# Squares and the value bias move from GpSimd to VectorE; low-rank weights trade places with the second tile's queries

## The diff under test

VectorE now squares all of chunks 2 and 3 in two operations and adds them once; TensorE sums the four remaining blocks in four matmuls of 512 columns instead of four of 128. VectorE forms the value bias in one scaling and seven fused multiply-adds, after the bound check and the value weights. GpSimd keeps the low-rank split, behind the last keys. On VectorE the second tile's queries come ahead of the bound check. The beside steps move by one or more.

```diff
-    SQUARES_AT = {2: 8, 3: 17}
-    FOLD_AT = {1: 0, 2: 9, 3: 18}
-    KEYS_AT = {1: 4, 2: 13, 3: 21}
-    MOST_AT = 22
-    QUERIES_AT = {2: 27, 3: 28, 4: 52, 5: 53, 6: 77, 7: 78}
-    VO_AT, W_AT, SUM_BIAS_AT = 29, 34, 50
-    TAIL_AT = [54, 79, 102]
+    SQUARES_AT = {2: 9, 3: 18}
+    FOLD_AT = {1: 0, 2: 10, 3: 19}
+    KEYS_AT = {1: 5, 2: 14, 3: 23}
+    MOST_AT = 27
+    QUERIES_AT = {2: 25, 3: 26, 4: 53, 5: 54, 6: 78, 7: 79}
+    VO_AT, W_AT, SUM_BIAS_AT = 31, 35, 51
+    TAIL_AT = [55, 80, 103]
...
# gpsimd
-            for c in range(2, CHUNKS):
-
-                pool.wait_ge(x_in[c][0], 16)
-                pool.wait_ge(squares_used, c - 1)
-                pool.tensor_tensor(sq[:, 0:4, :], xt[:, c, 0:4, :], xt[:, c, 0:4, :], ALU.mult).then_inc(squared_pool, 1)
-
-
+
+            pool.wait_ge(keys_ready, CHUNKS)
             pool.wait_ge(lora_in, LORA_IN)
             pool.tensor_scalar(lora_sb[:, 1, :], lora_sb[:, 1, :], coef[:, :], LORA_SCALE, ALU.mult, ALU.mult).then_inc(lora_ready, 1)
...
-            pool.tensor_scalar(bv_part[:, :], wo_sb[:, 0, :], bv_sb[:, 0:1], None, ALU.mult).then_inc(bv_step, 1)
-            for a in range(1, KB):
-                pool.wait_ge(bv_step, 2 * a - 1)
-                pool.tensor_scalar(bv_one[:, :], wo_sb[:, a, :], bv_sb[:, a:a + 1], None, ALU.mult).then_inc(bv_step, 1)
-                pool.wait_ge(bv_step, 2 * a)
-                pool.tensor_tensor(bv_part[:, :], bv_part[:, :], bv_one[:, :], ALU.add).then_inc(bv_step, 1)
...
# tensor, add_squares
                 for i in range(4):
-                    last = nc.tensor.matmul(ps[32 * i:32 * i + 32, SHARED, bass.ts(i, P)], sq_sel[:, :], sq[:, 0, bass.ts(i, P)],
-                                            start=False, stop=True)
+                    last = nc.tensor.matmul(ps[32 * i:32 * i + 32, SHARED, :], sq_sel[:, :], sq[:, i, :], start=False, stop=True)
...
# vector
             def square_chunk(c):
 
+                dve.wait_ge(x_in[c][0], 16)
                 dve.wait_ge(x_in[c][1], 16)
                 dve.wait_ge(squares_used, c - 1)
                 ch = Chain()
-                ch.then(nc.vector.tensor_tensor(sq[:, 4:8, :], xt[:, c, 4:8, :], xt[:, c, 4:8, :], ALU.mult))
+                for half in range(2):
+                    blocks = slice(4 * half, 4 * half + 4)
+                    ch.put(nc.vector.tensor_tensor(sq[:, blocks, :], xt[:, c, blocks, :], xt[:, c, blocks, :], ALU.mult))
                 ch.end()
-                dve.wait_ge(squared_pool, c - 1)
-                ch = Chain()
-                ch.then(nc.vector.tensor_tensor(sq[:, 0:4, :], sq[:, 0:4, :], sq[:, 4:8, :], ALU.add))
-                ch.then(nc.vector.tensor_tensor(sq[:, 0:2, :], sq[:, 0:2, :], sq[:, 2:4, :], ALU.add))
-                ch.end()
-                nc.vector.tensor_tensor(sq[:, 0, :], sq[:, 0, :], sq[:, 1, :], ALU.add).then_inc(squares_added, 1)
+                nc.vector.tensor_tensor(sq[:, 0:4, :], sq[:, 0:4, :], sq[:, 4:8, :], ALU.add).then_inc(squares_added, 1)
...
+            def weigh_bias():
+
+                for part in wo_in:
+                    dve.wait_ge(part, 16)
+                nc.vector.tensor_scalar(bv_part[:, :], wo_sb[:, 0, :], bv_sb[:, 0:1], None, ALU.mult).then_inc(bv_step, 1)
+                for a in range(1, KB):
+                    dve.wait_ge(bv_step, a)
+                    nc.vector.scalar_tensor_tensor(out=bv_part[:, :], in0=wo_sb[:, a, :], scalar=bv_sb[:, a:a + 1], in1=bv_part[:, :],
+                                                   op0=ALU.mult, op1=ALU.add).then_inc(bv_step, 1)
+                dve.wait_ge(bv_step, KB)
...
                 chunk_latents(c)
                 move_keys(c)
-            value_weights()
             dve.wait_ge(q_read, 3)
-            judge()
             prepare_queries(1)
             for g in (2, 3):
                 move_queries(g, ("queries", g), 0)
+            judge()
+            value_weights()
+            weigh_bias()
             prepare_queries(2)
             projection_weights()
```

More of the change, by code:

```diff
@@ L99, in build_block @@
         USES += [("down", c), ("fold", c), ("keys", c)]
-    USES += [("top",), ("most",), ("tight",), ("queries", 2), ("queries", 3), ("vo", 0), ("vo", 1)]
+    USES += [("queries", 2), ("queries", 3), ("top",), ("most",), ("tight",), ("vo", 0), ("vo", 1)]
     USES += [("w", k) for k in range(2 * KB)]
@@ L184, in build_block @@
         bv_part = sb("bv_part", [P, D], F32)
-        bv_one = sb("bv_one", [P, D], F32)
         w_vo = sb("w_vo", [P, 2, D], F32R)
@@ L206, in build_block @@
         mean_ps, down_w = sem("mean_ps"), sem("down_w")
-        squared_act, squared_dve, squared_pool, squares_added, squares_used = (
-            sem(n) for n in ("squared_act", "squared_dve", "squared_pool", "squares_added", "squares_used"))
+        squared_act, squared_dve, squares_added, squares_used = (
+            sem(n) for n in ("squared_act", "squared_dve", "squares_added", "squares_used"))
         first_down, first_part, first_fold, first_turn = (sem(n) for n in ("first_down", "first_part", "first_fold", "first_turn"))
@@ L342, in _ @@
             pool.tensor_tensor(lora_low[:, :, :], lora_sb[:, :, :], lora_high[:, :, :].bitcast(F32), ALU.subtract).then_inc(lora_ready, 1)
-            pool.wait_ge(vo_in, VO_IN)
-            for half in wo_in:
-                pool.wait_ge(half, 16)
-            pool.tensor_scalar(bv_part[:, :], wo_sb[:, 0, :], bv_sb[:, 0:1], None, ALU.mult).then_inc(bv_step, 1)
-            for a in range(1, KB):
-                pool.wait_ge(bv_step, 2 * a - 1)
-                pool.tensor_scalar(bv_one[:, :], wo_sb[:, a, :], bv_sb[:, a:a + 1], None, ALU.mult).then_inc(bv_step, 1)
-                pool.wait_ge(bv_step, 2 * a)
-                pool.tensor_tensor(bv_part[:, :], bv_part[:, :], bv_one[:, :], ALU.add).then_inc(bv_step, 1)
             def add_biases(again):
@@ L599, in sum_bias @@
             def sum_bias(half):
-                pe.wait_ge(bv_step, 2 * KB - 1)
+                pe.wait_ge(bv_step, KB)
                 take_shared(("bias", half))
@@ L1059, in dense_weights @@
                 dve.sem_inc(shared_empty, 1)
-                dve.wait_ge(bv_step, max(1, 2 * kb))
                 split_two(w_eff[:, HIGH, kb, cols], w_eff[:, LOW, kb, cols], w_in_t[:, kb, cols])
```

## What the kernel has to compute

```python
def _L0_attn_ref(x, Wq_d, bq_d, W_qk, b_qk, Wkv_d, bkv_d, Wv_u, bv_u, Wo, bo):   # x: layernorm of (2, 2048, 1024)
    C_q = x @ Wq_d + bq_d                       # 12 latents
    C_kv = x @ Wkv_d + bkv_d                    # 4 latents
    q = (C_q @ W_qk + b_qk).reshape(b, s, 32, 4)
    scores = jnp.einsum('bqhd,bkd->bhqk', q, C_kv) / jnp.sqrt(4.0)
    attn = jax.nn.softmax(scores, axis=-1)
    V = (C_kv @ Wv_u + bv_u).reshape(b, s, 32, 32)
    out = jnp.einsum('bhqk,bkhd->bqhd', attn, V).reshape(b, s, 1024)
    return out @ Wo + bo

def _L0_ffn_ref(x, lora_A, lora_B, W, bias, lora_weights):
    h = jnp.einsum('bsd,nrd->nbsr', x, lora_A)
    lora_out = jnp.einsum('nbsr,nor->bso', h, lora_B * (2.0 * lora_weights)[:, None, None])
    return jnp.einsum('bsd,od->bso', x, W) + bias + lora_out

x = x + _L0_attn_ref(_layernorm(x), ...)
x = x + _L0_ffn_ref(_layernorm(x), ...)
```

## Where the time went without the edit

| What | Value |
|---|---|
| time, median of 3 runs | 373.15 us (373.0 to 375.59) |
| span of the profiled execution, slowest core | 369.3 us (the cores: 365.5 to 369.3) |
| TensorE matmuls, ScalarE, VectorE, GpSimd busy | 341.7, 263.5, 149.6, 78.1 us |
| 40 to 60 us: TensorE busy, granted clock | 13.75 us, 0.92 |
| 60 to 80 us | 19.25 us, 0.83 |
| 80 to 100 us | 14.79 us, 0.77 |
| 100 to 120 us | 19.33 us, 0.72 |
| 120 to 140 us | 19.79 us, 1.00 |
| 200 to 300 us | 99.94 of 100 us, 1.00 |
| queries of tile 1 on VectorE (GpSimd busy beside it) | 92.23 to 97.85 us |
| queries of tile 3 on VectorE (GpSimd idle) | 193.05 to 195.31 us |
| low-rank work on GpSimd | 49.41 to 57.11 us |
| value bias on GpSimd | 82.10 to 122.83 us |
| value weights laid out (`lv`) on VectorE | 80.81 us, 2.43 us long |

### Profiler output for the unedited kernel

The page is one execution under the profiler, slowest core; times in us unless marked ns, Lnnn a source line. Parts: engine busy times, 40 slices in busy tenths (PEclk is TensorE's granted clock), DMA queues, the critical chain, the costliest instruction groups (busy, mean ns, idle before and its releaser), DMA issues. The chain is left out here.

```text
span 369.3 us, 5744 instructions; the slowest of 8 cores (365.5 to 369.3 us)
## 1 busy us (share of the span) xinstructions
PE 341.7 (93%) x2186; PEld 118.3 (32%) x2186; DVE 149.6 (41%) x325; ACT 263.5 (71%) x275; POOL 78.1 (21%) x54
## 2 busy tenths in 40 slices
PE   7788984989699999999999999999999999999894
PEld 5252121121111333322233333223333233332673
DVE  4467788463663677752461002251001450000540
ACT  2359892795557888879997778998777997778010
POOL 3013091019999200009010000020000020000020
PEclk9998995896759999999999999999999999999998
DMA  7999980093000000000000000000000000000001
GB/s 186 321 345 347 315 302 20 0 340 116 0 3 0 2 0 2 0 2 1 3 0 2 28 2 28 2 1 2 28 3 28 2 1 2 28 2 28 2 2 61
DMA packets 5705, 23.59 MB, mean 64 GB/s; under 512 B 1049, under 2 KB 1194, under 8 KB 4778
## 3 DMA queue, kind: packets, MB, share of 16 engines
q1 hardware_dynamic: 5368, 23.09, 18.8%
q10 hardware_dynamic: 306, 0.08, 0.1%
HBM read 21.07 MB, written 2.10 MB: 63 GB/s over the span
## 5 line engine op out<-in xcount | busy, mean ns | idle before, releaser
L412 ACT ACTIVATE probs<-ps 128x1024 f32<-128x1024 f32 x256 | 251.4, 1033 | 65.5 <-PE ps L710 64.7
L726 PE MATMUL ps<-probs,c_wide 128*32 128x512 f32 x1024 | 143.6, 634 | 1.5 <-ACT probs L412 0.8
L710 PE MATMUL ps<-q_in,key_t 27*128 27x512 bf16 x512 | 93.3, 398 | 0.6 <-issue 0.3
L710 PEld LDWEIGHTS ps<-q_in,key_t 27*128 27x128 bf16 x512 | 23.0, 91 | 150.5 <-issue 147.1
L364 POOL TENSOR_TENSOR y<-y,ffn_bias 128x1024 f32<-128x1024 f32 x4 | 9.5, 2372 | 169.4 <-DVE yc L1102 116.3
L641 PE MATMUL ps<-w_eff,y_t 128*128 128x512 f32 x144 | 43.0, 420 | 0.0
L1133 DVE SCALAR_TENSOR_TENSOR y<-ps,y_stat,y 128x512 f32<-128x512 f32 x8 | 6.0, 750 | 90.2 <-PE ps L641 83.4
L726 PEld LDWEIGHTS ps<-probs,c_wide 128*32 128x32 f32 x1024 | 20.6, 110 | 33.4 <-issue 20.8
L641 PEld LDWEIGHTS ps<-w_eff,y_t 128*128 128x128 f32 x144 | 24.3, 188 | 11.3 <-issue 8.2
L351 POOL TENSOR_SCALAR bv_one<-wo_sb,bv_sb 128x1024 f32<-128x1024 f32 x7 | 20.1, 2872 | 0.7
L358 POOL TENSOR_TENSOR y<-y,attn_bias 128x1024 f32<-128x1024 f32 x4 | 9.3, 2373 | 43.1 <-DVE attn_bias L1047 43.1
(11 more groups left out here) (166 smaller groups left out, 252.2 us busy)
## 6 DMA issues: line engine op xcount, KB each, us to landing
xt<-x_t SPq DMA_DIRECT2D x6, 1024.0 KB, 17.6
w_in_t<-w_t SPq DMA_DIRECT2D x1, 4096.0 KB, 26.7
wo_sb<-wo SPq DMA_DIRECT2D x2, 2048.0 KB, 11.2
xt<-x_t SPq DMA_DIRECT2D x4, 512.0 KB, 8.2
y<-x_own SPq DMA_DIRECT2D x4, 512.0 KB, 11.1
out<-y SPq DMA_DIRECT2D x8, 256.0 KB, 2.0
attn_bias<-bo SPq DMA_DIRECT2D x1, 512.0 KB, 23.3
ffn_bias<-bias_ffn SPq DMA_DIRECT2D x1, 512.0 KB, 25.3
```

Source lines behind the costliest of these rows:

```text
L412: nc.scalar.activation(probs[:, step % PROBS, bass.ts(pair, 2 * N)], ps[:, bank:bank + 2, :].rearrange("p a n -> p (a n)"), ACT.Exp).then_ ...
L710: last = nc.tensor.matmul(ps[:, 2 * (i % SLOTS) + r % 2, :], key_t[rows, bass.ts(kt, P)], q_in[rows, 2 * p + hh, :], start=True, stop=True)
L726: last = nc.tensor.matmul(ps[32 * r:32 * r + 32, SUMS, :], c_wide[:, kt, at:at + 32], probs[:, n % PROBS, bass.ts(r, N)], start=(step % ST ...
```

## Expected

TensorE was taken to bound the kernel, busy without a gap from 120 us, with waits and half clock before. 15.5 us removed against 15 added nearly cancel; a shorter slow spell may leave 1 us: 372 us, range 365 to 377.

## On the chip

Change in run time: +2.2%.

| | before | after |
|---|---|---|
| time, median of the runs | 374.37 us (4 runs) | 382.06 us (4 runs) |
| ratio after / before | | 1.0218, 95% interval 1.0165 to 1.0272 |
| span of the profiled execution, slowest core | 369.3 us | 380.5 us |
| spans of the eight cores | 365.5 to 369.3 us | 373.8 to 380.5 us |

In some runs of any kernel one die is disturbed and some per cent slower: such runs stand in the medians given and not in the ratios (here one run of each kernel, 400.12 us before and 395.6 us after). By the ratio the change costs 8.1 us (0.0218 x 373.15). The page of the kernel after, core 0: the span, busy times, and slices of 9.5 us.

What follows compares the result with a forecast made beforehand.

Steps and rivals of the forecast that it cites:

- The early gain: Before the second tile's queries: TensorE's waits for chunk 2's keys and the largest latent go, with slow-clock spells, 15.5 us.
- the longer squares: TensorE's squares in two chunks: 0.65 us more in each.
- The bias ahead of the value weights: VectorE's bias, 9.4 us, delays the first eviction of the value weights: 8 us of TensorE wait, 3 us slow clock.
- The queries beside the low-rank split: Second tile's queries come some 8 us after the last keys, TensorE after 4: wait about 4 us, as before.
- The tail one step later: Tails beside the walk, after the change: the prediction has no term for their later step.
- strongest way to a slower kernel: Queries' wait grows, half clock lasts to the bias: some 5 us more, 378 us; slower by over 1% given 0.24.

## Review

### Why the prediction was wrong

It forecast 372 us, a small gain or none, with a range up to 377; the measured ratio is 1.0218, 8 us more than before. The main cause: three waits of TensorE for VectorE that the change makes or lengthens (8.9, 6.2 and 3.0 us), with spells of half clock behind them, outweigh the waits that it removes. Of the 9 us between forecast and outcome on the core that the forecast was made for, about 6 come from the third wait, which the forecast had at nothing. Taking them away one at a time lowered the ratio by 0.028 (the seven multiply-adds of the value bias left out: 0.9938), by 0.018 (GpSimd's low-rank split started behind the second tile's queries: 1.0034) and by 0.010 (the second tile's sums copied ahead of the tail's deviation: 1.0118), and all three together took it to 0.9631. The multiply-adds were left out and not moved, so the first of these kernels and the last do less than a complete one.

- **The early gain: right.** The 6.5 us wait for chunk 2's keys and the 1.9 us wait for the largest latent went, and the granted clock between 60 and 80 us rose from 0.83 to 1.00. The forecast put what is removed at 15.5 us and the longer squares at 1.3 us; just ahead of the second tile's queries the kernel after was 12.9 us ahead at the same step of the walk on core 5, and 11.4 us by the medians of the cores. The terms as written add up to 15.2 us removed and 14.8 us added rather than 15.5 and 15, which changes little.
- **The bias ahead of the value weights: right in mechanism and size.** VectorE forms the value bias ahead of emptying the first half of the value weights. Forecast: seven operations of 1.2 us, 8 us of wait and 3 us of slow clock. Measured: 1.285 us each, 8.9 us of wait, half clock from 118 to 126 us, 10.8 us of lead lost between steps 33 and 34 of the walk, and 11.3 us back at the start of the low-rank product when the multiply-adds were left out. It is the largest cost, but it was in the sum.
- **The queries beside the low-rank split: under-sized.** GpSimd's low-rank split now runs beside the second tile's queries, and the prediction took a wait of about 4 us and a slow spell no worse than before, so that nothing was added. The wait was 6.2 us on every core, against 3.3 before on core 5 and down to 0.6 us on another core. One VectorE operation of 0.29 us stood for 4.55 us until GpSimd's subtraction of 4.50 us ended. TensorE reached the queries step at 81.6 us, 4 us after the last keys, and they came at 87.8, about 10 after them, not 8. That VectorE and GpSimd hold each other up there is also what the Trainium skill has, in "SBUF — State Buffer", section "SBUF: two separate sides": a pair of ports is shared by the two, and where a VectorE operation reads two inputs from SBUF and GpSimd's reads SBUF too, the one that starts first keeps the pair for its whole instruction. The trace agrees: GpSimd's operation had started 0.10 us earlier, and VectorE's ended 0.15 us after it. The forecast's strongest way to a slower kernel was that this wait grows and the half clock behind it lasts through to the bias. The wait grew, but the granted clock was back at 1.00 from 100 to 112 us.
- **The tail one step later: the step that failed.** The change puts each tail one step later, and the prediction took that for nothing. The copy of the second tile's sums stands on VectorE behind the second transposed half of the first tail and behind the deviation, 4.5 us after that half's transposes in both kernels (187.90 to 192.44 us, then 194.39 to 198.93). The sums are wanted at a fixed step of the walk, and a transpose one step later leaves one step (2.8 us) less: the wait went from 0.2 to 3.0 us, with half clock from 200 to 208 us on core 0. Between steps 64 and 72 of the walk, where it falls, core 5 went from 1.1 to 7.4 us behind the kernel before. Taken out of the kernel after, this gave 5.4 us at the last scores; put alone into the kernel before, it cost 4.8 us there and 1.2% in the trace (the ratio of the timed runs is 1.0215, the medians of the same runs give 1.015, and this difference stays open).
- **One core's trace was read as the chip's.** On core 5 of the kernel before, the low-rank product started at 120.9 us, on the others between 111.1 and 119.2. The forecast gain was that of the latest core. Most of this spread is gone at the dense product (187.7 to 191.5): a core that came early split W while GpSimd's bias still ran and was slowed by it. On the earliest core VectorE operations of 0.43 and 0.69 us took 2.33 and 2.73 us there and the bias ended at 129.0 us; on core 5 it ended at 122.8 us.

The sum on core 5: forecast 1 us faster, measured 8.3 us slower at the last values. At step 42 of the walk the kernel after was 0.9 us behind, with one block of the low-rank product (some 1.2 us) less done: about 3 us worse than forecast, which an early lead of 12.9 instead of 14.2 us and a queries' wait of 6.2 instead of 4 us make up. Between steps 64 and 72 it lost 6.3 us more, where the tail was left out.

With the bias back on GpSimd alone the ratio stayed at 1.0215: waits of 7.0, 3.8, 1.9 and 0.6 us took the place of 6.2, 0.7 and 8.9. In the traces that kernel's last scores came 2.7 us earlier than with the bias on VectorE, against 13.2 us with the multiply-adds left out, so the engine matters little in that stretch. That the bias costs as much wherever it stands ahead of the value weights is argued from the order of the code; a kernel with the whole bias elsewhere was not tried.

### What to carry to other kernels

A stage that steps along in TensorE's program order has a slack for each hand-over, and moving a block by one step changes all of them: after each shift list every wait with its distance in steps, also far behind the edit, where a copy that stood 0.2 us late became 3.0 us late. Work taken off a collision point is not gone: look at what stands in the place it goes to, on both engines, and price a long operation ahead of an eviction by its whole length. Where cores differ before the edit, take the forecast from several of them.

### What the runs showed of the hardware

- A VectorE operation with two SBUF inputs and 0.29 us of work took 4.55 us beside GpSimd's 4.50 us subtraction, and one of 0.69 us took 4.93. The busy time counts all of this as work.
- That collision is not only for large operations: eight copies of 32x16 took 4.62 us beside GpSimd's bias and 1.54 without it. In the kernel before, splits of W of 0.43 and 0.69 us took 2.33 and 2.73 us beside the bias.
- The 3.0 us wait for the sums was followed by some 8 us at half clock on core 0 of the kernel after, and by about 3 us on core 0 of the kernel before with later tails. On core 4 of the kernel after it was as long and no half clock followed (granted clock 1.00 from 190 to 210 us). So one wait has no fixed price. The clock was never seen between its two levels: every clock record in the traces of these kernels is 0.50 or 1.00, where the same eight matmuls took 1.94 and 1.07 us; groups in between (1.37 us) and means in between are stretches in which it changed. The Trainium skill says the same in "TensorE: Matmul & The Clock Gate", section "What's actually happening": 1.2 or 2.4 GHz and nothing between.
